# Exchanging two neighbouring GpSimd operations in a pipelined graph-layer kernel

### What is the reference?

```python
# layer 0: attention-like weights over the adjacency
w = (q * (adj @ (k * mask))).sum(-1) / 16 * mask
x1 = layernorm(x + softmax(w)[:, None] * (x @ Wv))
# layer 1: hypergraph convolution, relu, layer norm, convolution
H  = adj != 0                       # Be = 1 / column sums of H, Dn = 1 / (H @ adj[0])
h  = relu(Dn * H @ (Be * H.T @ (x1 @ W1.T)) + b1)
h  = (h - mean(h)) * rsqrt(var(h) + 1e-5) * gamma + beta
y  = Dn * H @ (Be * H.T @ (h @ W2.T)) + b2
out = layernorm(x1 + y + x1)        # the layer returns y + x1, the caller adds x1 again
```

### Which lines change?

On POOL, inside the loop's step, `square_blocks` (the sum that writes `q`) is called before `x1_rstd` (the power) instead of after it. The step's other calls keep their order, and so do all other engines. The operations before the loop and after it are as they were.

```diff
                 square_pair(g, 1)
+                square_blocks(g)
                 x1_rstd(n)
-                square_blocks(g)
                 if m:
                     masked_adj(m)
```

### What does the profiler show before the change?

One profiled execution on the slowest core, in us unless ns is written; L12 is line 12 of the kernel. 1 busy time (PEld: TensorE's weight loads), 2 busy tenths in 40 slices (PEclk: granted clock), 3 DMA queues, 4 the chain that ended last, 5 costly groups with the idle time before them and its releaser, 6 DMA issues. The chain is left out here.

```text
span 448.4 us, 7783 instructions
## 1 busy us (share of the span) xinstructions
PE 405.7 (90%) x2644; PEld 363.0 (81%) x2644; DVE 344.3 (77%) x1082; ACT 258.3 (58%) x456; POOL 216.7 (48%) x175
## 2 busy tenths in 40 slices
PE   7689998998989899998989899897998989899873
PEld 6568888897888888888888789787898888888771
DVE  2365879697887879787887979787697887879665
ACT  3347455575747556574846557573475747555662
POOL 1433636355554645456363635636255554635352
PEclk9989999999999999999999999997999999999997
DMA  8620506141241515023161514225122241511102
GB/s 269 238 72 3 185 2 187 49 113 76 68 168 48 188 49 174 15 106 131 48 187 48 185 53 107 82 54 183 48 104 87 71 166 47 142 48 25 47 1 94
DMA packets 19487, 44.48 MB, mean 99 GB/s; under 512 B 4340, under 2 KB 4468, under 8 KB 19444
## 3 DMA queue, kind: packets, MB, share of 16 engines
q1 hardware_dynamic: 19160, 43.20, 29.4%
q10 hardware_dynamic: 288, 0.79, 0.5%
HBM read 35.56 MB, written 8.42 MB: 98 GB/s over the span
## 5 line engine op out<-in xcount | busy, mean ns | idle before, releaser
L260 PE MATMUL ps<-w_hi,h_lo 128*128 128x258 f32 x256 | 74.6, 291 | 1.4 <-issue 1.4
L260 PE MATMUL ps<-w_hi,h_hi 128*128 128x258 f32 x256 | 73.4, 287 | 0.0
L260 PE MATMUL ps<-w_lo,h_hi 128*128 128x258 f32 x256 | 72.9, 285 | 0.0
L668 DVE TENSOR_TENSOR h_lo<-h,h_hi 128x512 fp32r<-128x512 f32 x64 | 59.6, 932 | 15.8 <-ACT h_hi L477 15.6
L860 POOL TENSOR_TENSOR base<-x,b_half 128x1024 f32<-128x1024 f32 x16 | 38.8, 2424 | 62.7 <-DVE f L704 62.7
L474 ACT ACTIVATE h<-ps,vec_cols 128x512 f32<-128x512 f32 x64 | 43.5, 679 | 32.3 <-PE ps L260 31.3
L865 POOL TENSOR_TENSOR q<-sq 128x512 f32<-128x512 f32 x32 | 45.8, 1432 | 30.1 <-ACT sq L481 30.1
L493 ACT ACTIVATE x<-r,nmr,rstd 128x256 f32<-128x256 f32 x64 | 33.3, 591 | 39.8 <-DVE nmr L657 39.8
L260 PE MATMUL ps<-zt_hi,w_lo 128*128 128x512 f32 x128 | 55.8, 436 | 0.0
L260 PE MATMUL ps<-zt_hi,w_hi 128*128 128x512 f32 x128 | 50.9, 398 | 0.0
L260 PE MATMUL ps<-zt_lo,w_hi 128*128 128x512 f32 x128 | 50.6, 395 | 0.0
(11 more groups left out here) (101 smaller groups left out, 1034.9 us busy)
## 6 DMA issues: line engine op xcount, KB each, us to landing
xt_in<-in_xt SPq DMA_DIRECT2D x16, 512.0 KB, 7.4
x_in<-in_x SPq DMA_DIRECT2D x16, 512.0 KB, 7.0
out_x<-y SPq DMA_DIRECT2D x15, 512.0 KB, 2.6
at_in<-in_adj_t SPq DMA_DIRECT2D x16, 256.0 KB, 5.1
a_in<-in_adj SPq DMA_DIRECT2D x16, 256.0 KB, 5.3
mask_in<-in_nodemask SPq DMA_DIRECT2D x16, 256.0 KB, 6.0
dn_rows<-dn_dram SPq DMA_DIRECT2D x16, 256.0 KB, 4.6
f<-in_w_t SPq DMA_DIRECT2D x2, 512.0 KB, 9.3
```

The lines of the kernel that those rows point to most:

```text
L260: mm = nc.tensor.matmul(o, w[a], m[b], start=first and j == 0, stop=last and j == 2)
L668: V.tensor_tensor(h_lo[:, hc, :], h[:, hc, :], h_hi[:, hc, :].bitcast(F32), ALU.subtract).then_inc(s["h_lo_ready"], 1)
```

### What were the times without the change?

| what | value |
|---|---|
| time, median of 3 runs | 448.48 us (446.55 to 451.11) |
| profiled execution | 450.2 us, its span 448.4 us |
| PE busy | 405.7 us, 90% |
| DVE (VectorE) busy | 344.3 us, 77% |
| ACT (ScalarE) busy | 258.3 us, 58% |
| POOL (GpSimd) busy | 216.7 us, 48% |
| granted TensorE clock, mean | 0.981 of full |
| DMA | 44.48 MB, mean 99 GB/s |

### Did it help?

Faster: a run takes 4.8% less time than it did.

With the two operations exchanged the kernel takes 426.51 us (median of 4, 425.06 to 429.95) against 448.55 us before: a ratio of 0.9517 (95% interval 0.944 to 0.9594), 22.0 us less. The profiled execution after took 425.06 us, with a span of 423.3 us and a mean granted clock of 0.985.

The account below looks back on a forecast made before the run. TensorE was taken to bound the kernel, waiting 22.8 us for q in 15 steps. Removing all gave 448.5 - 22.8 = 425.7 us; a hold in every step, 14 x 0.82 + 1.5 = 13 us less, 435.5; a mixture, 431.0, range 424.0 to 438.5.

Parts of the forecast that it names:

- The sum fits the idle time: On POOL, q runs from about 226.7 to 228.0, before TensorE asks at about 229.64; the power still starts at 228.86.
- The next gate: TensorE's next projections also need xt's low part, ending at 232.27 behind VectorE's bias product of 1.22 us, seemingly held while POOL adds.
- a hold in every step: Mask landed, masked adjacency holds VectorE's bias product as long as q did: 0.82 us gained a step, 13 us in all, 435.5.
- How often it is held: Whether the mask lands before the power ends at 229.88: median gives 230.83, this step just before; a mixture expected, hence 431.
- neither case: The two cases for VectorE's bias product behind the power: held by the masked adjacency, 435.5 us, or slipping through, 425.7 us.
- The free case: Mask not landed, VectorE's bias product slips through, xt's low part ends near 231.3: a step gains all 1.53 us, 425.7.
- What a step gains: TensorE's projections of the next group start earlier: by 1.53 us if the bias product is free, 0.82 us if held.
- no hold at all: VectorE's bias product is free in every step and the whole 22.8 us of TensorE's wait goes: 425.7 us.
- The way to slower: VectorE's other bias product loses its turn to q; 14 steps lose about 0.4 us each, 454; slower by over 1%: 0.04.

### Why was the prediction right, and which sizes it missed?

**The main cause.** TensorE bounds this kernel, and in each of 15 steps it stood still until GpSimd had added the sum of squares `q`: 22.8 us in the profile before. GpSimd was idle for 2.18 us just before the power -1/2 of a variance that stood ahead of that sum; the sum now runs in that time. The wait is gone from the trace, and the time fell by 22.0 us, from 448.55 to 426.51. Both directions were tested. With a stop put back at the same place (TensorE made to wait there for the low part of xt, the next group's transposed input), `q` early and VectorE free as after the change in all but three steps, the kernel took 455.4 us; with GpSimd's old order and TensorE asking for `q` one product later, 440.9 us. That the 22.0 us come so near the 22.8 is in part luck: most steps gained 1.75 us, more than the 1.5 of idle, two gained only some 0.65, and a stretch at half clock in the profile before (last section) is not there after.

**The sum fits the idle time.** The forecast had `q` done in GpSimd's idle time, 1.6 us before TensorE asks, and the power, the operation it now precedes, undelayed. Measured: 1.4 us ahead, and the power still idles 0.79 us for its variance. Right.

**The next gate.** It said that TensorE's next product also needs the low part of xt, and that VectorE's short bias product ahead of that is held while GpSimd adds, and would be again if the masked adjacency, GpSimd's next operation, came at once. Right: with a second sum of the same size put behind the power the bias product took 1.25 us instead of 0.16, TensorE waited 10.4 us for xt's low part, and the kernel took 436.3 us. That is within 1 us of the 435.5 forecast for a hold in every step, in part by luck, as such a step gained less than forecast (below). The Trainium skill, "SBUF — State Buffer", section "SBUF: two separate sides", has a VectorE operation with two SBUF inputs and a GpSimd operation that reads SBUF contend for one port pair, which whichever starts first holds for its whole instruction. The trace agrees: the held product ends 0.02 us after the sum (226.37 and 226.35), and the masked adjacency, second in line behind xt's subtraction, takes 2.35 us where it takes 1.30 by itself, when it is made to wait for that subtraction.

**How often it is held: missed.** The forecast leaned to neither case and put 431 us between them. In the profile after, the masked adjacency mostly still waits for its mask when the power ends:

```profile
POOL am L850 <- DMA mask_in<-in_nodemask: 9.6, 11, 3.3
```

The longest of these waits, 3.3 us, lies ahead of the loop; the ten others are the loop's. So the hold came in 2 of the 14 steps that need xt: once on the bias product (1.24 us), once on the subtraction behind it (2.33 us). The free case is the common one, and the kernel came out 4.5 us below the forecast.

**What a step gains: missed in size.** The forecast gave a step without the hold 1.53 us, the stop as the profile shows it, and a held one 0.82. For the 0.82 it let the next product start 0.04 us behind xt's low part, which no row gives; behind the second sum it started 0.06 us behind it (227.50 and 227.56). Measured from transposes to transposes, a free step went from 25.75 to 24.00, 1.75 us, and a held one to 25.10, 0.65 us. A stop costs TensorE some 0.2 us beyond its idle time as the profile counts it: without it the stretch from the transposes to the next projections lasts 1.89 us instead of 1.96, and that from the small transpose of the softmax row to the transposes of `q` 7.35 us (237.23 to 244.58) instead of 7.51 (247.90 to 256.92 less the 1.51 of idle). Most of this is the tail of the last matmul before the stop: its record is 0.28 us long, while the next matmul otherwise starts 0.12 us behind it. A held step still has a stop, of 0.84 us: with 24.00 and the 0.2 that makes 25.04, near the 25.10. So the 425.7 us forecast for no hold at all was no floor: with the masked adjacency made to wait until xt's low part was done, in every step, the kernel took 423.8.

**The way to slower did not happen.** Of VectorE's other bias product, which waits for the pair sum to end, it was feared that it would lose its turn to `q`. In one step of the profile after it asked at 217.01, was done at 217.80, and `q` began at 217.86; it was so in every step of the profiles with the new order. But `q` waits by a semaphore for the pair sum that it adds, and began 0.08 us behind that sum's end (217.78). So these rows do not show which engine would come first without that wait. The forecast's reason against this way was an operation of GpSimd that stood ready behind the old `q`. It called it a sum; it is the masked adjacency, whose row in the profile before is this:

```profile
231.08 2.35 POOL L850 TENSOR_TENSOR am<-a_in,mask_in 128x512 f32<-128x512 f32 x1
```

It took 2.35 us instead of 1.30 beside VectorE's subtraction of xt (231.06 to 232.27), so VectorE did come first there.

### What carries over to other kernels?

When the bounding engine waits for a result of an engine with idle time, see whether the idle time stands just ahead of that result's own instruction, behind one that waits for something else: then the order is the cost, and an exchange adds no work. Read next which input becomes the gate once the first is early, and what the moved operation held or hid in its old place; here that was worth 10 of the 22 us. Test such a claim by putting the wait back alone, with everything else left as the change made it, and look in the trace whether it was left so in every step.

### What did the runs show of the hardware that was not expected?

A stop of TensorE can cost more than itself. In the profile before, stops of 1.5 us left the granted clock at 1.00, but one stop lasted 2.90 us, from 306.9 to 309.8, and while it lasted, at 308.9, the clock fell to half, the 1.2 GHz level; it was 1.00 again from 315.8. The windows of that stretch (us; busy us and instructions of TensorE's matmuls, its weight loads, VectorE, ScalarE and GpSimd; granted clock, DMA share, GB/s):

```profile
306.00:308.00 2.00, 0.89 (x8) 0.68 (x6) 1.93 (x9) 0.00 (x0) 0.51 (x1) 1.00 1.01 370
308.00:310.00 2.00, 0.21 (x1) 0.21 (x2) 1.82 (x3) 0.21 (x1) 2.00 (x3) 0.73 0.54 219
310.00:312.00 2.00, 2.00 (x11) 2.00 (x11) 1.58 (x2) 2.00 (x5) 2.00 (x1) 0.50 0.01 4
312.00:314.00 2.00, 2.00 (x9) 1.90 (x9) 0.00 (x0) 0.50 (x2) 0.04 (x1) 0.50 0.00 0
314.00:318.00 4.00, 4.00 (x19) 3.28 (x19) 3.29 (x17) 0.59 (x1) 1.38 (x3) 0.78 0.00 0
318.00:322.00 4.00, 4.00 (x33) 3.87 (x32) 2.19 (x10) 3.23 (x7) 0.83 (x1) 1.00 0.00 0
```

The step that ends with this stop lasted 27.13 us and the one after it 28.46, together 4.1 us above two steps of 25.75. VectorE was late in that step: one of its `h_lo` subtractions (the low part of the hidden features) had taken 1.75 us beside a pair sum of GpSimd that began 0.08 us ahead of it, where the same subtraction of another step took 0.68 (at 220.79). That this made the stop long is read from one trace and was not tested by a run. The rows, with a later subtraction that nothing held:

```profile
298.27 1.29 POOL L865 TENSOR_TENSOR q<-sq 128x512 f32<-128x512 f32 x1 [1.24 <-ACT sq L481]
```

```profile
298.35 1.75 DVE L668 TENSOR_TENSOR h_lo<-h,h_hi 128x512 fp32r<-128x512 f32 x1
301.34 0.67 DVE L668 TENSOR_TENSOR h_lo<-h,h_hi 128x512 fp32r<-128x512 f32 x1
```

After the change the same meeting (an `h_lo` of 1.77 us at 284.22) ends in a wait of 1.05 us for xt's low part, the third of the three, and the granted clock is 1.00 all the way from 44 to 390 us. What sets which of the two engines comes first there was not tried.
